# Routing of the last block moved up within the shared experts' rounds, and VectorE's steps behind the attention reordered

**Profiler page.** The page is one execution under the profiler, slowest core; times in us unless marked ns, Lnnn a source line. Parts: engine busy times, 40 slices in busy tenths (PEclk is TensorE's granted clock), DMA queues, the critical chain, the costliest instruction groups (busy, mean ns, idle before and its releaser), DMA issues.

```text
span 1174.6 us, 21733 instructions
## 1 busy us (share of the span) xinstructions
PE 1086.3 (92%) x5802; PEld 915.0 (78%) x5802; DVE 763.4 (65%) x2030; ACT 760.9 (65%) x1502; POOL 554.6 (47%) x660
## 2 busy tenths in 40 slices
PE   3999999998999999999989889799999999998586
PEld 3778887877887787888768777699999999998232
DVE  4962344655659744665456665478888888887397
ACT  3776646564557666565645556379999999998022
POOL 3300010453336106363523576547777777777354
PEclk9999999999999999999999999989999999999699
DMA  5457101022224485032221632499999999996896
GB/s 177 140 180 254 37 1 39 35 109 84 72 87 158 182 287 205 35 126 81 109 81 65 221 131 104 162 301 320 325 332 322 324 324 328 325 328 207 331 419 269
DMA packets 79616, 223.58 MB, mean 190 GB/s; under 512 B 13730, under 2 KB 35618, under 8 KB 76962
## 3 DMA queue, kind: packets, MB, share of 16 engines
q1 hardware_dynamic: 53042, 146.11, 37.2%
q0 software_dynamic: 20736, 62.94, 13.5%
q10 hardware_dynamic: 5776, 13.76, 3.1%
HBM read 143.08 MB, written 96.89 MB: 204 GB/s over the span
## 4 chain that ended last, share of the span: by engine, by line
PE 79%; DVE 7%; DMA 5%; ACT 2%; issue 2%; POOL 2%; SPq 1%; DVEq 0%; ACTq 0%; POOLq 0%
PE bank L25 25%; PE bank L27 24%; PE bank L26 23%; PE bank L1645 4%; DMA y_in<-y_scratch 4%; PE bank L1836 2%; PE bank L624 1%; DMA first_y<-y_scratch 1%; ACT y_out L1718 1%; POOL norm_tmp L436 1%; PE bank L536 1%; DVE s_pairs L1169 0%; DVE stats L1051 0%; DVE v_lo L1076 0%; DMA y_scratch<-y_out,y_index 0%
## 5 line engine op out<-in xcount | busy, mean ns | idle before, releaser
L1616 POOL DMA_INDIRECT y_scratch<-y_out,y_index x240 | 240.2, 1001 | 95.2 <-issue 54.4
L1169 DVE TENSOR_TENSOR s_pairs<-s_f,s_pairs 128x512 fp32r<-128x512 f32 x128 | 88.6, 692 | 215.4 <-ACT s_pairs L855 214.1
L25 PE MATMUL bank<-s_pairs,v_hi 128*128 128x512 f32 x512 | 204.9, 400 | 15.5 <-DVE s_pairs L1169 8.8
L471 POOL DMA_INDIRECT rows_scratch<-token_rows,row_index x168 | 170.0, 1012 | 87.2 <-issue 44.3
L27 PE MATMUL bank<-s_pairs,v_lo 128*128 128x512 f32 x512 | 201.1, 393 | 0.0
L26 PE MATMUL bank<-s_pairs,v_hi 128*128 128x512 f32 x512 | 200.1, 391 | 0.0
L849 ACT ACTIVATE s_f<-bank,last_bias 128x512 f32<-128x512 f32 x120 | 82.6, 688 | 178.0 <-PE bank L27 178.0
L25 PEld LDWEIGHTS bank<-s_pairs,v_hi 128*128 128x128 f32 x512 | 96.1, 188 | 41.3 <-issue 15.3
L25 PE MATMUL bank<-uT_hi,w_up_hi 128*128 128x384 f32 x320 | 115.8, 362 | 1.9 <-DVE w_up_lo L1758 1.8
L27 PEld LDWEIGHTS bank<-s_pairs,v_lo 128*128 128x128 f32 x512 | 96.2, 188 | 22.1
L26 PEld LDWEIGHTS bank<-s_pairs,v_hi 128*128 128x128 f32 x512 | 96.2, 188 | 19.6
(11 more groups left out here) (299 smaller groups left out, 2698.2 us busy)
## 6 DMA issues: line engine op xcount, KB each, us to landing
first_rows<-rows_scratch SPq DMA_DIRECT2D x41, 480.0 KB
x_rows<-rows_scratch SPq DMA_DIRECT2D x40, 480.0 KB
first_w<-in_expert_w SPq DMA_DIRECT2D x41, 384.0 KB
rows_scratch<-in_fill_rows SPq DMA_DIRECT2D x32, 480.0 KB, 12.1
w_raw<-in_expert_w SPq DMA_DIRECT2D x40, 384.0 KB
first_y<-y_scratch SPq DMA_DIRECT2D x9, 1536.0 KB, 18.6
y_in<-y_scratch SPq DMA_DIRECT2D x7, 1536.0 KB, 20.5
u_scratch<-u_blk ACTq DMA_DIRECT2D x8, 1024.0 KB, 4.4
```

The costliest lines, as they stand in the source:

```text
L25: pe.matmul(out, w[0], x[0], start=first, stop=False)
L471: pool.indirect_dma_start(rows_dram, bass.IndirectOffsetOnAxis(ap=row_index[slot(B)][:, t, c:c + 1], axis=0), token_rows[slot(B)][:, t, :] ...
L1169: dve.tensor_tensor(s_lo[j % 2], s_f32[:, j % 2, :], s_hi[j % 2].bitcast(F32), ALU.subtract).then_inc(Z["s_lo_ready"], 1)
L1616: pool.indirect_dma_start(y_dram, bass.IndirectOffsetOnAxis(ap=y_index[k][:, t:t + 1], axis=0), y_out[k][:, t, :], None).then_inc(M[scatte ...
```

**Old kernel.**

- time, median of 3 runs: 1178.04 us (1177.32 to 1178.69)
- the profiled execution: 1176.41 us, span 1174.6 us
- PE busy: 1086.3 us, 92%
- DVE busy: 763.4 us, 65%
- ACT busy: 760.9 us, 65%
- POOL busy: 554.6 us, 47%
- chain that ended last: PE 79%, DVE 7%, DMA 5%, ACT 2%, issue 2%, POOL 2%

**Task.**

```python
# attention unit, D = 256, E = 512, S = 128
uv = silu(xn @ uv_w.T); u, v, base = uv[..., :E], uv[..., E:2*E], uv[..., 2*E:]
q, k = rope(base * gamma + beta)
out = x * res_scale + (u * (square(relu((q @ k.T + w_rel) / sqrt(S))) @ v)) @ o_w.T
# experts
scores = sigmoid(xf @ gate_weight.T)
sfc = scores + e_score_correction_bias
group_scores = sfc.reshape(T, 8, 4).max(-1)         # the best 4 groups are kept
topk_idx = top_k(where(kept, sfc, 0), 6)
tw = 2.5 * scores[topk_idx] / sum(scores[topk_idx])
routed = sum over experts of combine[:, e] * (silu(xf @ g_e.T) * (xf @ u_e.T)) @ dn_e.T
shared = (silu(xf @ sg.T) * (xf @ su.T)) @ sd.T
# model
x = x + layernorm(attention(layernorm(x)))
xf = layernorm(x); x = x + layernorm(routed(xf) + shared(xf))
```

**Change tried.** No instruction is added or taken away; the lists of four engines are reordered. On VectorE, the grouping of block 6 comes before the first product, and its weights and row indices come before the second product and the splitting of block 1. On all engines the routing of block 7 moves up: its transposes to round 1, its logits and their transposes in round 2 to before the second half of the up-projection, its ranks on TensorE from round 3 to the end of round 2, and its row indices to the beginning of round 3. GpSimd scatters three tiles of block 6 before, and three behind, the second step for the norm of block 7, instead of six behind it.

```diff
--- before.py
+++ after.py
@@ -512,8 +512,9 @@
                 scatter(B - 2, 9, 18)
                 post_rstd(B, 0)
                 scatter(B - 2, 18, ALL)
+                scatter(B - 1, 0, 3)
                 post_rstd(B, 1)
-                scatter(B - 1, 0, 6)
+                scatter(B - 1, 3, 6)
                 rows_rstd(B, 0)
                 scatter(B - 1, 6, 8)
                 rows_rstd(B, 1)
@@ -768,23 +769,23 @@
                 project_output(NBLK - 1, 1)
                 for n in range(NBLK):
                     shared_up(n + 1, 0)
+                    if n == 1:
+                        turn_half(NBLK - 1, 0)
                     if n == 2:
-                        turn_half(NBLK - 1, 1)
+                        logits(NBLK - 1)
                     turn_shared(n + 2)
                     if n == NBLK - 2:
                         turn_units()
                     shared_down(n, range(TB if n != NBLK - 2 else 2))
+                    if n == 2:
+                        turn_logits(NBLK - 1)
+                    shared_up(n + 1, 1)
                     if n == 1:
-                        turn_half(NBLK - 1, 0)
+                        turn_half(NBLK - 1, 1)
                     if n == 2:
-                        logits(NBLK - 1)
-                    if n == 3:
                         ranks(NBLK - 1)
-                    shared_up(n + 1, 1)
                     if n == NBLK - 2:
                         shared_down(n, range(2, TB))
-                    if n == 2:
-                        turn_logits(NBLK - 1)
 
             @block.scalar
             def _(act):
@@ -1021,24 +1022,24 @@
                     shared_silu(n + 1, 0)
                     take_shared(n + 2)
                     if n == 1:
-                        normalise_half(NBLK - 1, 0)
+                        take_half(NBLK - 1, 0)
+                        normalise_half(NBLK - 1, 1)
                     if n == 2:
-                        take_half(NBLK - 1, 1)
+                        keep_logits(NBLK - 1)
                     split_act(n + 1, 0)
                     normalise_shared(n + 3)
                     if n != NBLK - 2:
                         shared_out(n)
-                    if n == 1:
-                        take_half(NBLK - 1, 0)
-                        normalise_half(NBLK - 1, 1)
                     if n == 2:
-                        keep_logits(NBLK - 1)
+                        sigmoid(NBLK - 1)
                     shared_silu(n + 1, 1)
                     split_act(n + 1, 1)
+                    if n == 0:
+                        normalise_half(NBLK - 1, 0)
+                    if n == 1:
+                        take_half(NBLK - 1, 1)
                     if n == NBLK - 2:
                         shared_out(n)
-                    if n == 2:
-                        sigmoid(NBLK - 1)
 
             @block.vector
             def _(dve):
@@ -1448,46 +1449,47 @@
                     dve.tensor_copy(unit_table[0:1, :, :], turned_units[0:1, :, 0:LIST]).then_inc(Z["table_ready"], 1)
 
                 B = NBLK - 2
-                shared_multiply(0, 0)
                 best_groups(B)
                 mask_groups(B)
-                shared_split(0, 0)
+                shared_multiply(0, 0)
                 best_experts(B)
                 choose_experts(B)
                 post_sum(NBLK - 1, 0, True)
                 post_sum(NBLK - 1, 1, True)
+                shared_split(0, 0)
+                weigh(B)
+                place_rows(B)
                 shared_multiply(0, 1)
                 split_shared(1)
-                weigh(B)
-                place_rows(B)
                 shared_split(0, 1)
                 for n in range(NBLK):
+                    if n == 3:
+                        place_rows(NBLK - 1)
                     shared_multiply(n + 1, 0)
                     if n == 0:
                         post_sum(NBLK - 1, 2, True)
                         post_sum(NBLK - 1, 3, True)
                     split_shared(n + 2)
-                    if n == 2:
-                        split_half(NBLK - 1, 1)
                     shared_split(n + 1, 0)
                     if n == 0:
                         post_norm(NBLK - 1, 0, True)
                         post_norm(NBLK - 1, 1, True)
                     if n == 1:
                         split_half(NBLK - 1, 0)
-                    if n == 3:
-                        weigh(NBLK - 1)
-                        place_rows(NBLK - 1)
+                    if n == 2:
+                        best_groups(NBLK - 1)
+                        mask_groups(NBLK - 1)
                     shared_multiply(n + 1, 1)
                     if n == 0:
                         post_norm(NBLK - 1, 2, True)
                         post_norm(NBLK - 1, 3, True)
                     shared_split(n + 1, 1)
+                    if n == 1:
+                        split_half(NBLK - 1, 1)
                     if n == 2:
-                        best_groups(NBLK - 1)
-                        mask_groups(NBLK - 1)
                         best_experts(NBLK - 1)
                         choose_experts(NBLK - 1)
+                        weigh(NBLK - 1)
                     if n == 4:
                         units_before()
                     if n == 5:
```

**Outcome.** Change in run time: +0.71%.

The kernel after takes 1187.3 us (median of 4 runs, 1186.52 to 1189.48) against 1178.37 us before in the same comparison (median of 4, 1177.32 to 1179.39): 8.9 us more, ratio 1.0071, 95% interval 1.0054 to 1.0087. The forecast was 1182.6 us, range 1179.3 to 1185.6: slower was right, but the loss is nearly double the forecast, and the time lies outside the range.

The account below looks back on a forecast made before the run. TensorE was taken to set the pace from attention's end to the first expert unit. Wait 5.5 us, less 1.4 given back, plus 0.5 in the front, made 4.6 us more: 1182.6 us, range 1179.3 to 1185.6.

Parts of the forecast that it names:

- the end is set by the rounds, not by the scatters: End of round seven: the units' table, needed by the next stage's loads, comes then; earlier scatters alone move no end.
- The gain in the scatters themselves: GpSimd: block 6's scatters end some 4 us earlier, and the last block's may start 3 us earlier.
- The way to a faster kernel that it named: Scatters' landing holds the first rows, rounds regain waits at a steadier clock: about 1175 us; faster by over 0.2%: 0.08.
- the wait: TensorE at the last block's ranks, behind round three's second up-projection, waits for chosen experts: about 5.5 us instead of 0.78.
- the front: After attention: the 2.10 us wait vanishes, but weights and row indices delay block 1's splitting; about 0 to 0.5 us lost.
- what is given back: Ranks' old place: the 0.78 us wait and the 0.63 us before the next projection vanish, 1.4 us together.

**Why the prediction was right in direction and wrong in size.**

- **Main cause, shown.** The kernel became 8.9 us slower mainly because TensorE, the engine that sets the pace of the shared experts' rounds, now stands at the ranks' matmuls of block 7 for the experts to be chosen: 6.28 us against 0.78 us before. (The ranks are small matmuls that count from the chosen experts where each token's row goes.) In the trace before, three quarters of a round (the first up-projection half, the transposes and the down-projection) lay between the logits' transposes and the ranks and covered the choice; after, only one up-projection half does. The stretch with this wait grew by 5.7 of the 8.5 us that the traces differ by. With the ranks alone moved ahead of that work in the kernel before, it took 1185.14 us against 1178.0 us, with a wait of 7.46 us. With the ranks alone put back in the kernel after, with the row indices that need them, it took 1182.42 us against 1187.3 us. So this one move is worth 5 to 7 us.
- **Right: the end is set by the rounds, not by the scatters.** The prediction held that the earlier scatters of GpSimd bring nothing while the table of units is late. The table came 8.5 us later, counted from the start of the stage, and behind it both traces take the same time to the end within 0.6 us. The gain in the scatters themselves was forecast too high: counted from the start of the stage, those of block 6 ended 2.4 us earlier (some 4 were forecast), and the last block's began 0.6 us earlier (3 were forecast), since their row indices hang on the late ranks. The way to a faster kernel that it named, in which the scatters' landing holds the first rows, did not occur.
- **Right in kind, too small: the wait.** The prediction put the wait at 5.5 us: 2.6 for silu, product, rounded copy and residue, 1.7 for choosing, and the remaining 1.2 for part of a table load and the grouping. The trace has 6.28 us. The first two came out (2.6 and 1.8 us); the rest was 1.9 us. ScalarE loads the sigmoid's table, computes for 0.28 us and loads silu's table again, 1.28 us each, before the silu that the choice stands behind. The grouping of block 7 (2.4 us on VectorE) is partly in the way too: the silu was done at 717.27, the product started at 717.81, behind the last step of the grouping. The timelines of ScalarE and VectorE after:

```profile
713.79 1.28 ACT L891 ACT_TABLE_LOAD   x1
715.08 0.28 ACT L891 ACTIVATE score<-bank 128x128 f32<-128x128 f32 x1
715.38 1.28 ACT L980 ACT_TABLE_LOAD   x1
716.67 0.60 ACT L980 ACTIVATE s_f<-bank 128x512 f32<-128x512 f32 x1
```

```profile
717.48 0.29 DVE L1240 TENSOR_TENSOR base<-base 128x128 f32<-128x128 f32 x1
717.81 0.69 DVE L1393 TENSOR_TENSOR s_f<-s_f,bank 128x512 f32<-128x512 f32 x1
...
719.20 0.69 DVE L1400 TENSOR_TENSOR kT_lo<-s_f,kT_hi 128x512 fp32r<-128x512 f32 x1 [0.69 <-ACT kT_hi L988]
719.80 0.47 DVE L1246 MAX8 top<-base 128x8 f32<-128x32 f32 x4
```

  The up-projection was done at about 715.3, when that second load began; the silu's input was there for 1.4 us before the silu ran. The Trainium skill, "ScalarE: Activation LUTs", section "What ACT_TABLE_LOAD costs", states about 1283 ns for the load itself and, with a drain of about 1380 ns, about 2.66 us for a whole switch. The load agrees with the 1.28 us here, the whole does not: the silu started 1.29 us after its load began, so the measured figure is the one to use.
- **Missing from the sum: the clock, 1.4 us.** This step of the prediction failed outright: it priced the wait by its length alone and put the slow products behind it at nothing. TensorE was granted full speed (2.4 GHz) from 712 to 716, a mean of 0.70 while it stood still and 0.50 (1.2 GHz) from 721.5 to 724; the products behind the wait took 0.63 us instead of 0.39 until 724.66. With the wait filled with matmuls that nobody reads, the granted clock stayed at 1.00 and that stretch took 12.92 us instead of 14.34. The Trainium skill, "TensorE: Matmul & The Clock Gate", section "What's actually happening", says that the gate passes fewer pulses when the engine has not been busy, which is what these rows show. The trace before already showed such a price. Behind the wait of 2.10 us for the post-attention sums the first product of the output projection took 0.58 us, the next ones 0.41 us each, and from 674.28 on 0.28 us; the granted clock from 671 to 675 was 0.60. Timeline of TensorE before:

```profile
671.56 0.41 PE L26 MATMUL bank<-o_w_lo,pair 128*128 128x256 f32 x1
...
674.28 0.28 PE L27 MATMUL bank<-o_w_hi,pair 128*128 128x256 f32 x1
```

- **Too small: the front (the steps behind the attention, ahead of the first round), 0 to 0.5 us forecast, 1.4 us measured.** Weights and row indices of block 6 (3.5 us) went ahead of block 1's residues. The vanished wait of 2.10 us came back as 3.43 us at the up-projection that needs those residues. With only this new order of VectorE and GpSimd, and block 7's routing as before, the transposes of block 2 came 1.4 us later and the kernel took 1180.44 us against 1178.0 us. Over the four traces with this order the stretch is 1.2 to 2.2 us longer.
- **Left out: rounds 0 and 1, 1.4 us.** Block 7's first transposes went ahead of block 3's and of the down-projection. They need rows that ScalarE scales only when GpSimd has the factors, and ScalarE waits for these ahead of the next silu. ScalarE's timeline after has that wait:

```profile
693.40 1.09 ACT L872 ACTIVATE last_rows<-x_res,shift,rstd 128x256 f32<-128x256 f32 x2 [1.68 <-POOL shift L456]
```

  TensorE stood 4.02 us instead of 3.27 us and behind it the four transposes took 1.12 us instead of 0.60. This share is read from the traces; it was not tried alone, and it varies: the three traces that have these moves give 1.4, 2.6 and 1.5 us. By the times, the kernel after with the ranks put back took 2.0 us more than the kernel with the front alone, with intervals that overlap, and that difference holds block 7's early logits and sigmoid too.
- **Right: what is given back.** The prediction forecast 1.4 us of waits regained at and behind the ranks' old place. The trace before has 0.78, 0.20 and 0.63 us there, 1.6 us, and the trace after has none of them.

The sum of the forecast was 5.5 (wait) - 1.4 (regained) + 0.5 (front) = 4.6 us. With the terms measured in the trace after it is 6.3 + 1.4 (clock) + 1.4 (front) + 1.4 (rounds 0 and 1) - 1.6 = 8.9 us, against 8.5 us in the traces and 8.9 us in the times. Equality with the times is partly luck: the front and rounds 0 and 1 each vary by about 1 us from trace to trace. Of the missing 4.3 us, the wait's length gives 0.8, the clock 1.4, the front 0.9 and rounds 0 and 1 1.4, less 0.2 that was regained in addition.

**What to carry to other kernels.**

Before a consumer is moved up in the list of the engine that sets the pace, add up the chain on the other engines from its last input to it, and keep at least that much independent work between them: moving a producer up gains only what the other engines' queues let through. When an idle time of TensorE grows by some microseconds, price the slow products behind it as well. And an interleaved function of another activation table costs two loads, ahead of whatever the pacing engine waits for next.

**What the runs showed of the hardware that was not expected.**

Adding 5.5 us of useless matmuls to TensorE, in its wait of 6.28 us, made the stretch 1.4 us shorter, since the granted clock stayed up. And the same wait has different prices: in round 0, behind a wait of 3.42 to 3.44 us at the same place, the same twelve products took 4.20 us (675.68 to 679.88, the kernel after with the ranks put back), 4.42 us (the kernel before with the front's new order alone), 4.43 us (after) and 5.26 us (675.08 to 680.34, the kernel after with the later wait filled). Four traces of the same list of instructions up to there spread by 1.1 us, so differences of this size between single traces should be read stretch by stretch.
